# Cross attention of 128 queries over 12,544 keys: scores in sixteen 32x32 tiles, probabilities turned on VectorE, blocks of 1536 keys

## The chip, the cores and the metric

The kernel runs on one core of one Trainium2 chip. The metric is the device time of one execution, in microseconds, lower being better. The engines are called PE (TensorE, the matrix engine), DVE (VectorE), ACT (ScalarE), POOL (GpSimd) and SP (SyncE, which here only issues DMAs).

## The reference

One layer of a perceiver: cross attention from 128 rows of `x` (width 512) to 12,544 rows of a context (width 512), then a gated linear attention layer, then a mixture of 16 experts. Nearly all the work is in the first part, which is, cut to what matters:

```python
def _w8a8_linear(x, w, b):
    qx, sx = _dyn_quant(x)          # per row, round(x / s) within +-127
    qw, sw = _quant_weight(w)
    return jnp.einsum('bnc,oc->bno', qx, qw) * (sx * sw[:, 0]) + b

# B = 1, N = 128 queries, L = 12544 keys, C = 512, H = 16 heads, D = 32
q = _w8a8_linear(layernorm(x), wq, bq).reshape(B, N, H, D).transpose(0, 2, 1, 3)
k = (cond @ wk.T + bk).reshape(B, L, H, D).transpose(0, 2, 1, 3)
v = (cond @ wv.T + bv).reshape(B, L, H, D).transpose(0, 2, 1, 3)
scores = jnp.einsum('bhnd,bhld->bhnl', q, k) / sqrt(D) + mask[:, None]
o = jnp.einsum('bhnl,bhld->bhnd', jax.nn.softmax(scores, axis=-1), v)
x = x + _w8a8_linear(o.transpose(0, 2, 1, 3).reshape(B, N, C), wo, bo)
x = x + gla(layernorm(x)); x = x + experts(layernorm(x))
```

## The kernel before

The kernel is written engine by engine, with semaphores set by hand; the order of the calls in each engine's block is the order in which it works. There is no scheduler.

**Blocks.** The context is taken in 25 blocks of keys, the first of 256 and the others of 512. A block's context arrives transposed (channels on partitions) in `raw`. ACT copies it to `c_hi` in the matrix engine's rounded float32 format, and POOL subtracts to get the remainder `c_lo`. `project_keys` and `project_values` then form K and V with three products each (hi by hi, hi by lo, lo by hi), four chunks of channels each, which makes 12 matmuls of 512 columns into one bank. Four such groups give K of a block (one for each four heads), and four give V (one for each 128 keys).

**Scores.** K is kept as a rounded part and a remainder (`k_hi` by ACT, `k_lo` by DVE in `keys_lo`), and three DMAs for each four heads stack them, 96 rows high, in `k_stack`; `q_stack` holds the matching parts of q. `score_pair` issues one matmul of 96 rows by 512 columns for each of two heads. Queries are on partitions, keys along the free dimension.

**Softmax.** For each head of each block DVE's `mask_pair` adds the mask, negates, and takes a running minimum over the keys in one instruction (`neg_max` is its accumulator). ACT's `exponentials` then works out exp, with the sum of the row. The factor by which old results shrink is turned by PE once in each block (`rescale_turn`).

**Probabilities times V.** `turn` transposes 128x128 pieces of the probabilities through the matrix engine into banks `ps_t`; DVE (odd tiles, `keep`) and ACT (even tiles) copy them to `probT`. `apply` multiplies with V in four column tiles of 32 (one for each head of a group), 128 moving columns each, into `bank_o`. `fold` on DVE adds the block's result to `acc`.

**Order.** PE's block runs `period(p)`: for each q of the four groups of heads, it scores two heads of the next group, does half of a projection of K of block p + 1, turns two tiles, does the other half, scores the other two heads, half of V, turns two tiles, the other half of V, and applies the four tiles. A period in which all blocks have 512 keys is therefore four such steps. `last_period` has no projections. The tail after the last block (lines 630 on) is the inverse of the sums, the output projection, the gated linear attention and the experts.

## Time and profile before

| | us |
|---|---|
| median of three runs | 1112.01 (1109.4 to 1112.46) |
| span of the profiled execution | 1107.5 |
| PE busy in it | 1062.4 |
| DVE busy | 729.8 |
| ACT busy | 609.8 |
| POOL busy | 194.3 |

The span is the time from the first to the last recorded instruction. The profiled execution's own device time is its span and what lies around it; the profile gives 1107.5 us for the span, and the runs' median is 4.5 us more. An engine's busy time counts instructions in work, also where two of them overlap in its pipeline. Matmuls are recorded with their starts, and their ends are modelled, so that the distance between the starts of two matmuls says more about their cost than the length of either.

### The profile page before, as it was taken

To read this page: it belongs to the slowest core of one execution; us is meant where nothing else is said; L and a number is where in the kernel's file an instruction comes from. 1 tells how busy PE (TensorE), PEld (TensorE's weight loads), DVE (VectorE), ACT (ScalarE), POOL (GpSimd) and SP (SyncE) were. 2 spreads that over 40 slices of the span, in tenths; PEclk is the share of its full clock that TensorE was granted. 3 is DMA by queue.
4 is the path that set the end of the run, shared out by engine and by line. 5 is a ranking of instruction groups with operands and counts; after the bars stand their busy time and mean duration, and the time that the engine had idled before them with its cause. 6 is when DMAs were issued, how large, how long until landed. Compare 5 with 4: busy or idle time off the path is not lost.

```text
span 1107.5 us, 22937 instructions
## 1 busy us (share of the span) xinstructions
PE 1062.4 (96%) x8149; PEld 849.9 (77%) x8149; DVE 729.8 (66%) x1658; ACT 609.8 (55%) x1322; POOL 194.3 (18%) x129
## 2 busy tenths in 40 slices
PE   3699999999999999999999999999999999978998
PEld 3588888888888888888888888888888887745686
DVE  7466666666666666666666666666666667864896
ACT  2456555555555555555555555555555554554774
POOL 4111110110111011111101110110111010001396
PEclk9899999999999999999999999999999999999999
DMA  6687777678778767776886777677768766794292
GB/s 230 118 140 99 130 129 120 90 124 133 108 109 132 121 90 128 127 120 86 133 133 91 126 128 120 90 128 125 119 95 133 127 90 121 135 357 150 92 357 74
DMA packets 77612, 145.58 MB, mean 131 GB/s; under 512 B 7424, under 2 KB 27408, under 8 KB 74000
## 3 DMA queue, kind: packets, MB, share of 16 engines
q1 hardware_dynamic: 77584, 145.22, 72.3%
q8 instruction: 16, 0.26, 0.1%
q14 instruction: 12, 0.10, 0.0%
HBM read 67.07 MB, written 0.26 MB: 61 GB/s over the span
## 4 chain that ended last, share of the span: by engine, by line
PE 88%; DVE 4%; SPq 3%; DMA 3%; issue 1%; ACT 0%; POOLq 0%; POOL 0%; DVEq 0%; ACTq 0%
PE bank_k L439 24%; PE bank_v L453 23%; PE bank_t L487 14%; PE bank_s L473 9%; PE bank_o L503 8%; PE bank_s L731 4%; SPq L391 2%; PE bank_a L751 2%; PE bank_a L514 1%; DMA raw<-in_wo 1%; DMA ident<-in_eye 1%; SPq L386 1%; DMA q_stack<-q_lo 1%; DMA ids_sb<-in_expert_ids 1%; DVE prob L1048 1%
## 5 line engine op out<-in xcount | busy, mean ns | idle before, releaser
L790 ACT ACTIVATE prob<-prob,neg_max 128x512 f32<-128x512 f32 (+1 forms) x400 | 282.4, 707 | 293.4 <-DVE neg_max L1048 292.2
L1048 DVE CUSTOM_DVE_ANT_0 prob<-bank_s,mask_sb,neg_max 128x512 f32<-128x512 f32 (+1 forms) x394 | 274.6, 734 | 8.3 <-PE bank_s L473 8.3
L937 POOL TENSOR_TENSOR c_lo<-raw,c_hi 128x512 fp32r<-128x512 f32 (+1 forms) x100 | 125.3, 1264 | 773.9 <-ACT c_hi L772 773.9
L487 PE MATMUL bank_t<-ident,prob 128*128 128x128 f32 x1568 | 204.1, 273 | 1.4 <-ACT probT L796 1.3
L487 PEld LDWEIGHTS bank_t<-ident,prob 128*128 128x128 f32 x1568 | 183.4, 141 | 28.7 <-ACT probT L796 2.4
L439 PE MATMUL bank_k<-c_hi,wk_hi 128*128 128x512 f32 (+1 forms) x388 | 160.9, 415 | 15.1 <-POOL wk_lo L952 15.1
L1045 DVE TENSOR_TENSOR drop<-neg_max 128x2 f32<-128x2 f32 x199 | 43.7, 220 | 194.2 <-PE bank_s L473 193.1
L1064 DVE COPY probT<-bank_t 128x512 f32<-128x512 f32 x192 | 132.5, 690 | 56.9 <-PE bank_t L487 48.2
L453 PE MATMUL bank_v<-wv_hi,c_hi 128*128 128x512 f32 x388 | 161.0, 415 | 0.0
L453 PE MATMUL bank_v<-wv_hi,c_lo 128*128 128x512 f32 x388 | 153.4, 395 | 0.0
L439 PE MATMUL bank_k<-c_hi,wk_lo 128*128 128x512 f32 (+1 forms) x388 | 153.0, 394 | 0.0
L439 PE MATMUL bank_k<-c_lo,wk_hi 128*128 128x512 f32 (+1 forms) x388 | 152.8, 394 | 0.0
L453 PE MATMUL bank_v<-wv_lo,c_hi 128*128 128x512 f32 x388 | 152.7, 394 | 0.0
L473 PE MATMUL bank_s<-k_stack,q_stack 96*128 96x512 f32 (+1 forms) x394 | 133.8, 421 | 10.5 <-DMA q_stack<-q_lo 6.4
L796 ACT ACTIVATE probT<-bank_t 128x512 f32<-128x512 f32 x200 | 114.9, 576 | 2.8 <-PE bank_t L487 2.7
L1025 DVE TENSOR_TENSOR v_sb<-bank_v,bv_b 128x512 f32<-128x512 f32 x97 | 67.0, 691 | 67.7 <-PE bank_v L453 67.7
L503 PEld LDWEIGHTS bank_o<-probT,v_sb 128*32 128x32 f32 x3136 | 79.8, 110 | 37.0 <-issue 35.8
L503 PE MATMUL bank_o<-probT,v_sb 128*32 128x128 f32 x3136 | 107.9, 277 | 0.2
L781 ACT ACTIVATE k_hi<-bank_k,bk_c 128x512 fp32r<-128x512 f32 (+1 forms) x97 | 66.5, 685 | 65.3 <-PE bank_k L439 65.3
L439 PEld LDWEIGHTS bank_k<-c_hi,wk_hi 128*128 128x128 f32 x388 | 73.9, 191 | 28.2 <-ACT wv_hi L845 15.1
L473 PEld LDWEIGHTS bank_s<-k_stack,q_stack 96*128 96x128 f32 x394 | 66.9, 190 | 34.0 <-issue 14.3
L453 PEld LDWEIGHTS bank_v<-wv_hi,c_lo 128*128 128x128 f32 x388 | 72.7, 187 | 17.3
(252 smaller groups left out, 1193.2 us busy)
## 6 DMA issues: line engine op xcount, KB each, us to landing
k_stack<-k_hi SPq DMA_DIRECT2D x192, 256.0 KB, 5.9
raw<-in_ctx_rest SPq DMA_DIRECT2D x24, 1024.0 KB, 8.5
k_stack<-k_lo SPq DMA_DIRECT2D x96, 256.0 KB, 5.8
expert<-in_wg SPq DMA_DIRECT2D x16, 512.0 KB, 5.3
expert<-in_wu SPq DMA_DIRECT2D x16, 512.0 KB, 6.2
expert<-in_wd SPq DMA_DIRECT2D x16, 512.0 KB, 7.5
mask_sb<-in_mask SPq DMA_DIRECT2D x24, 256.0 KB, 6.7
v_sb<-in_wkT SPq DMA_DIRECT2D x1, 1024.0 KB, 6.7
```

Of the source, the lines that this page charges most:

```text
L439: mm = nc.tensor.matmul(keys_bank(s, g), a[:, c, g * P:(g + 1) * P], b[:, c, 0:width], start=(n == 0), stop=(n == 11))
L453: mm = nc.tensor.matmul(values_bank(s, t), a[:, c, t * P:(t + 1) * P], b[:, c, :], start=(n == 0), stop=(n == 11))
L473: nc.tensor.matmul(score_bank(s, HG * g + h)[:, 0:width], q_stack[:, h, g, :], k_stack[:, HG * g + h, 0:width], start=True, stop=True).the ...
L487: tr = nc.tensor.transpose(ps_t[t % 2][:, j * T:(j + 1) * T], prob[:, (HG * g + j) % SLOTS, t * P:(t + 1) * P], ident[:, :])
L503: mm = nc.tensor.matmul(bank["o"][j * D:(j + 1) * D, g * T:(g + 1) * T], v_sb[slot][:, t, h * D:(h + 1) * D], probT[:, t, j * T:(j + 1) * ...
L781: nc.scalar.activation(k_hi[g % 2][:, 0:width], keys_bank(s, g), ACT.Identity, bias=bk_c[:, g:g + 1]).then_inc(k_hi_ready, 1)
L790: nc.scalar.activation(at, at, ACT.Exp, bias=neg_max[slot][:, h:h + 1], scale=-1.0, accum_out=row_sum[slot][:, h:h + 1]).then_inc(prob_rea ...
L796: nc.scalar.activation(probT[:, t, :], ps_t[t % 2][:, :], ACT.Copy)\
L937: nc.gpsimd.tensor_tensor(c_lo[slot][:, c, 0:width], raw[slot][:, c, 0:width], c_hi[slot][:, c, 0:width].bitcast(F32), ALU.subtract)\
L1025: nc.vector.tensor_tensor(v_sb[slot][:, t, :], values_bank(s, t), bv_b[:, :], ALU.add)\
L1048: nc.vector.tensor_tensor_reduce(out=prob[:, h % SLOTS, 0:width], in0=score_bank(s, h)[:, 0:width], in1=mask_sb[slot][:, 0:width], scale=-1.0,
L1064: nc.vector.tensor_copy(probT[:, t, :], ps_t[1][:, :]).then_inc(kept_odd, 1)
```

## The change

The new kernel does the same arithmetic in another layout.

- Key blocks are of 1536 keys (three landings of 512, here called chunks); the first block is of 768 keys and the last of 1024, nine in all.
- Scores are formed in float32 from K as projected (no rounded part and remainder, no stacking, no DMA). A head has 32 rows of K, and each score matmul uses a 32x32 tile of the array. Four heads sit in the four row groups, and the keys of a block are cut in four quarters, one for each column group. One unit of work is then 32 queries by four heads: 16 matmuls of 384 columns, whose result has quarter i of the keys on partitions 32i to 32i + 31. There are 16 units in a block, and two of them make a pair; 72 pairs in all.
- The minimum over the keys now lies across partitions: DVE takes it for each quarter, PE turns the eight columns of a pair (`gather`), DVE reduces (`reduce_min`), PE spreads the result (`spread_min`), DVE copies it (`keep_max`), and only then can ACT's exponentials of the pair start.
- The probabilities are turned by DVE, in 32x32 squares (`turn`), with reads 4 elements apart; neither PE nor the copies to `probT` take part. V is formed with its keys in the matching order, so that the weights of its projection are read 4 elements apart.
- `apply` follows two pairs later: 12 tiles of keys by four heads, 64 moving columns each.
- Evictions of K and of V are ACT's, into rings (`k_ring`, `v_ring`); bv is added at the end. Projections are handed out by `groups_at`: 10 groups ahead of the loop, then three or four in each pair, two in pairs 56 to 63 and none in the last eight.
- `turn_factor` replaces `rescale_turn`, once in each block of 1536, with 64 small matmuls. The rounding of wo is spread over the last pairs (`wo_step`), and the tail's loads are issued during block 7 of 0 to 8.

The core of the diff:

```diff
+Q = 32
+NI = P // Q
+NT = T // Q
+HEADS = 4
+BLOCKS = 9
+UNITS = G * NT
+PAIRS = UNITS // 2
+ALL_UNITS = BLOCKS * UNITS
+ALL_PAIRS = BLOCKS * PAIRS
+COLS = 384
+TILES = 12
+V_SLOTS = 24
+K_PIECES = 17
+PROB_SLOTS = 3
+COLUMNS = UNITS * HEADS
+def groups_at(p):
+    first = (10, 14, 18, 22, 26, 29, 32, 35)
+    if p < 8:
+        return first[p]
+    if p < 56:
+        return 38 + 3 * (p - 8)
+    return min(ALL_GROUPS, 182 + 2 * (p - 56))
+                        a, b = ((hi, wv_hi), (hi, wv_lo), (lo, wv_hi))[m % 3]
+                        keys = a[:, cc, k - G:NI * width_of(c):width_of(c) // Q]
+                        mm = nc.tensor.matmul(to[:, :], keys, b[:, cc, :], start=(m == 0), stop=(m == 11))
...
+            def score(u):
+                s, g, t = u // UNITS, u % UNITS // NT, u % NT
+                chunks = chunks_of(s)
                 if t == 0:
+                    pe.wait_ge(kept, groups_before(chunks[-1]) + g + 1)
+                for r in range(HEADS):
+                    if u >= 1:
+                        pe.wait_ge(masked, HEADS * (u - 1) + r + 1)
+                    rows = slice(D * r, D * (r + 1))
+                    for i in range(NI):
+                        to = ps_head[r][Q * i:Q * (i + 1), :]
...
+                        else:
+                            first, step = RING[(s, g)]
+                            n = len(chunks)
+                            mm = nc.tensor.matmul(to[:, 0:P * n].rearrange("p (n k) -> p n k", n=n),
+                                                  q_sb[rows, g, Q * t:Q * (t + 1)],
+                                                  k_ring[rows, first:first + step * (n - 1) + 1:step,
+                                                         P * i:P * (i + 1)],
+                                                  start=True, stop=True, tile_position=(D * r, Q * i))
+                mm.then_inc(scored, 1)
...
+            def gather(p):
+                pe.wait_ge(masked, 2 * HEADS * (p + 1))
+                if p % PAIRS == 0 and p > 0:
+                    pe.wait_ge(scaled, 2 * (p // PAIRS))
+                nc.tensor.matmul(bank["a"][0:2 * HEADS, 0:P], nm_raw[p % 2][:, :], ident[:, :],
+                                 start=True, stop=True).then_inc(gathered, 1)
+            def spread_min(p):
+                pe.wait_ge(reduced, p + 1)
+                for i in range(NI):
+                    mm = nc.tensor.matmul(bank["a"][Q * i:Q * (i + 1), 256:256 + 2 * HEADS], nm_min[:, :],
+                                          ident[0:2 * HEADS, 0:2 * HEADS], start=True, stop=True,
+                                          tile_position=(0, Q * i))
+                mm.then_inc(spread, 1)
...
+            def turn_factor(s):
+                pe.wait_ge(factor_ready, s + 1)
+                turn_columns(factor, bank["a"]).then_inc(factor_turned, 1)
+            def apply(p):
+                s, g, half = p // PAIRS, p % PAIRS // 2, p % 2
+                pe.wait_ge(turned, 2 * HEADS * (p + 1))
-                for j in range(HG):
-                    h = HG * g + j
-                    mm = nc.tensor.matmul(bank["o"][j * D:(j + 1) * D, g * T:(g + 1) * T],
-                                          v_sb[slot][:, t, h * D:(h + 1) * D], probT[:, t, j * T:(j + 1) * T],
-                                          start=(t == 0), stop=(t == block_tiles(s) - 1),
-                                          tile_position=(0, j * D))
+                for j in range(tiles_of(s)):
+                    for r in range(HEADS):
+                        h = HEADS * g + r
+                        mm = nc.tensor.matmul(bank["o"][D * r:D * (r + 1), g * T + 2 * Q * half:g * T + 2 * Q * (half + 1)],
+                                              v_ring[:, (first + j) % V_SLOTS, h * D:(h + 1) * D],
+                                              probT[p % 2][:, r, j, :], start=(j == 0), stop=(j == tiles_of(s) - 1),
+                                              tile_position=(0, D * r))
+                mm.then_inc(applied, 1)
...
-                for q in range(G):
-                    s, g = (p, q + 1) if q < 3 else (p + 1, 0)
-                    score_pair(s, g, 0)
-                    project_keys(p + 1, q, 0)
-                    turn(p, q, 0)
-                    turn(p, q, 1)
-                    project_keys(p + 1, q, 1)
-                    score_pair(s, g, 2)
-                    project_values(p + 1, q, 0)
-                    if nt > 2:
-                        turn(p, q, 2)
-                        turn(p, q, 3)
-                    project_values(p + 1, q, 1)
-                    for t in range(nt):
-                        apply(p, q, t, parity)
-                if with_wo:
-                    pe.wait_ge(wo_scale_kept, 1)
-                rescale_turn(p)
...
+            for p in range(ALL_PAIRS):
+                todo = range(groups_at(p), groups_at(p + 1) if p + 1 < ALL_PAIRS else ALL_GROUPS)
+                score(2 * p)
+                for n in todo[0:1]:
+                    project(n, 0)
+                    project(n, 1)
+                if p % PAIRS == 0 and p > 0:
+                    turn_factor(p // PAIRS - 1)
+                if p >= 2:
+                    apply(p - 2)
+                score(2 * p + 1)
+                for n in todo[1:-1]:
+                    project(n, 0)
+                    project(n, 1)
+                for n in todo[1:][-1:]:
+                    project(n, 0)
+                gather(p)
+                for n in todo[1:][-1:]:
+                    project(n, 1)
+                spread_min(p)
...
+            def exponentials(u):
+                s, p = u // UNITS, u // 2
+                w = cols_of(s)
+                act.wait_ge(max_ready, p + 1)
+                for r in range(HEADS):
+                    n = HEADS * (u % UNITS) + r
+                    held = prob[u % PROB_SLOTS][:, r, 0:w]
+                    nc.scalar.activation(held, held, ACT.Exp, bias=neg_max[s % 2][:, n:n + 1], scale=-1.0,
+                                         accum_out=row_sum[s % 2][:, n:n + 1]).then_inc(prob_ready, 1)
...
+            def mask_unit(u):
+                s, t = u // UNITS, u % NT
+                w = cols_of(s)
+                dve.wait_ge(scored, u + 1)
+                for r in range(HEADS):
+                    n = HEADS * (u % UNITS) + r
+                    m = HEADS * (u % 2) + r
+                    if u >= PROB_SLOTS:
+                        dve.wait_ge(turned, HEADS * (u - PROB_SLOTS) + r + 1)
+                    nc.vector.tensor_tensor_reduce(out=prob[u % PROB_SLOTS][:, r, 0:w], in0=ps_head[r][:, 0:w],
+                                                   in1=mask_sb[:, t, 0:w], scale=-1.0,
+                                                   scalar=neg_max[1 - s % 2][:, n:n + 1], op0=ALU.add, op1=ALU.min,
+                                                   accum_out=nm_raw[u // 2 % 2][:, m:m + 1]).then_inc(masked, 1)
...
+            def turn(u, heads):
+                s, p = u // UNITS, u // 2
+                if u % 2 == 0 and heads[0] == 0 and p >= 2:
+                    dve.wait_ge(applied, p - 1)
+                for r in heads:
+                    dve.wait_ge(prob_ready, HEADS * u + r + 1)
+                    to = probT[p % 2][:, r, :, Q * (u % 2):Q * (u % 2 + 1)]
+                    held = prob[u % PROB_SLOTS][:, r, :]
...
+                    nc.vector.transpose(to[:, 0:4 * n, :].rearrange("p (n j) b -> p n j b", n=n),
+                                        held[:, 0:P * n].rearrange("p (n a j) -> p n j a", n=n, a=Q))\
+                      .then_inc(turned, 1)
+            def reduce_min(p):
+                dve.wait_ge(gathered, p + 1)
+                nc.vector.tensor_reduce(nm_min[:, :], bank["a"][0:2 * HEADS, 0:P].rearrange("m (i b) -> m b i", i=NI),
+                                        AX.X, ALU.min).then_inc(reduced, 1)
+            def keep_max(p):
+                s, n = p // PAIRS, 2 * HEADS * (p % PAIRS)
+                dve.wait_ge(spread, p + 1)
+                nc.vector.tensor_copy(neg_max[s % 2][:, n:n + 2 * HEADS], bank["a"][:, 256:256 + 2 * HEADS])\
+                  .then_inc(max_ready, 1)
...
+            for p in range(ALL_PAIRS):
+                s, q = p // PAIRS, p % PAIRS
+                if q == 0 and s >= 1:
+                    take_drop(s - 1)
+                mask_unit(2 * p)
+                if p >= 1:
+                    turn(2 * p - 2, (0, 1, 2, 3))
+                if q == 0 and s >= 1:
+                    rescale(s - 1)
+                mask_unit(2 * p + 1)
+                if q == 1 and s >= 1:
+                    fold(s - 1)
+                if p >= 1:
+                    turn(2 * p - 1, (0, 1))
+                reduce_min(p)
+                if p >= 1:
+                    turn(2 * p - 1, (2, 3))
+                keep_max(p)
...
```

Three places show how the order of the engines' work changes. The first is PE's row of instructions at one step of a block in the middle, before: the end of a V projection, the application, and the next step.

```order
L453 MATMUL bank_v<-wv_hi,c_lo 128x512
L503 MATMUL bank_o<-probT,v_sb 32x128 x16
L473 MATMUL bank_s<-k_stack,q_stack 128x512 x2
L439 MATMUL bank_k<-c_hi,wk_hi 128x512
L439 MATMUL bank_k<-c_lo,wk_hi 128x512
L439 MATMUL bank_k<-c_hi,wk_lo 128x512
L439 MATMUL bank_k<-c_hi,wk_hi 128x512
L439 MATMUL bank_k<-c_lo,wk_hi 128x512
L439 MATMUL bank_k<-c_hi,wk_lo 128x512
L487 MATMUL bank_t<-ident,prob 128x128 x8
```

The same engine in a pair of the new kernel, at the end of its first projection: line 459 is the projection (the names of buffers that share space read as the first of them), 537 is `apply`, 488 is `score`.

```order
L459 MATMUL bank_v<-c_lo_78,wk_hi 128x512
L459 MATMUL bank_v<-c_hi_74,wk_lo 128x512
L537 MATMUL bank_o<-probT_82,v_ring 32x64 x48
L488 MATMUL bank_s<-k_ring,q_sb 32x384 x8
L488 MATMUL bank_t<-k_ring,q_sb 32x384 x8
L459 MATMUL bank_k<-c_hi_74,wk_hi 128x512
```

The eight transposes have gone from the row, the application has 48 matmuls of half the width where it had 16, and the scores of four heads by 32 queries take 16 tile matmuls. Later in the same pair, still on PE, lines 500 and 506 are `gather` and `spread_min`:

```order
L459 MATMUL bank_v<-c_hi_74,wk_lo 128x512
L500 MATMUL bank_a<-ident,nm_raw_62 8x128
L459 MATMUL bank_v<-c_hi_74,wk_hi 128x512
L459 MATMUL bank_v<-c_lo_78,wk_hi 128x512
L459 MATMUL bank_v<-c_hi_74,wk_lo 128x512
L506 MATMUL bank_a<-ident,nm_min 32x8 x4
L488 MATMUL bank_s<-k_ring,q_sb 32x384 x8
L488 MATMUL bank_t<-k_ring,q_sb 32x384 x8
```

Half a projection (six matmuls, three of them shown) stands between the two, and the next pair's scores stand right behind the second. On DVE, a step before, where 1048 is `mask_pair`, 1064 `keep`, 1019 `keys_lo` and 1025 the addition of bv to V:

```order
L1064 COPY probT<-bank_t 128x512
L1045 TENSOR_TENSOR drop<-neg_max 128x2
L1048 ISA prob,neg_max<-bank_s,mask_sb,neg_max 128x512
L1048 ISA neg_max 128x1
L1048 ISA prob,neg_max<-bank_s,mask_sb,neg_max 128x512
L1048 ISA neg_max 128x1
L1019 SCALAR_TENSOR_TENSOR k_lo<-bank_k,bk_c,k_hi 128x512
L1064 COPY probT<-bank_t 128x512
L1025 TENSOR_TENSOR v_sb<-bank_v,bv_b 128x512
```

And in the new kernel, from the end of the first unit's transposes on (993 is `mask_unit`, 1013 `turn`, 1019 `reduce_min`, 1025 `keep_max`):

```order
L1013 STREAM_TRANSPOSE probT_81<-prob_84 128x12x32 x4
L993 ISA prob_84,nm_raw_62<-bank_s,mask_sb,neg_max_57 128x384
L993 ISA nm_raw_62 128x1
L993 ISA prob_84,nm_raw_62<-bank_s,mask_sb,neg_max_57 128x384
L993 ISA nm_raw_62 128x1
L993 ISA prob_84,nm_raw_62<-bank_t,mask_sb,neg_max_57 128x384
L993 ISA nm_raw_62 128x1
L993 ISA prob_84,nm_raw_62<-bank_t,mask_sb,neg_max_57 128x384
L993 ISA nm_raw_62 128x1
L1013 STREAM_TRANSPOSE probT_81<-prob_85 128x12x32 x2
L1019 TENSOR_REDUCE nm_min<-bank_a 8x32
L1013 STREAM_TRANSPOSE probT_81<-prob_85 128x12x32 x2
```

DVE's row no longer has copies of turned probabilities or work on K and V, and has four masks and four transposes for each unit in their place; the reduction of the gathered minima stands between the transposes.

## Rows read from the trace of the kernel before

**Rows 1.** The page: busy time by engine, and the chain that ended last by line.
```profile
PE 1062.4 (96%) x8149; PEld 849.9 (77%) x8149; DVE 729.8 (66%) x1658; ACT 609.8 (55%) x1322; POOL 194.3 (18%) x129
PE bank_k L439 24%; PE bank_v L453 23%; PE bank_t L487 14%; PE bank_s L473 9%; PE bank_o L503 8%; PE bank_s L731 4%; SPq L391 2%; PE bank_a L751 2%; PE bank_a L514 1%; DMA raw<-in_wo 1%; DMA ident<-in_eye 1%; SPq L386 1%; DMA q_stack<-q_lo 1%; DMA ids_sb<-in_expert_ids 1%; DVE prob L1048 1%
```

**Rows 2.** Windows by stage: window, length, busy and count by engine, clock, DMA share, GB/s.
```profile
46.30:961.20 914.90, 913.28 (x7317) 740.57 (x7315) 596.80 (x1449) 509.35 (x1170) 116.90 (x92) 1.00 0.74 117
961.20:983.40 22.20, 18.54 (x212) 13.03 (x209) 15.88 (x45) 17.68 (x39) 0.00 (x0) 0.92 1.06 326
983.40:1107.50 124.10, 111.55 (x512) 79.53 (x512) 89.55 (x112) 67.68 (x83) 58.59 (x17) 0.97 0.57 188
```

**Rows 3.** Timeline, PE, one step of a period: start, length, instruction, count.
```profile
508.30 0.29 PE L503 MATMUL bank_o<-probT,v_sb 128*32 128x128 f32 x4
508.52 0.74 PE L473 MATMUL bank_s<-k_stack,q_stack 96*128 96x512 f32 x2
509.10 0.40 PE L439 MATMUL bank_k<-c_hi,wk_hi 128*128 128x512 f32 x1
...
510.49 1.04 PE L487 MATMUL bank_t<-ident,prob 128*128 128x128 f32 x8
511.29 0.48 PE L439 MATMUL bank_k<-c_hi,wk_hi 128*128 128x512 f32 x1
...
516.65 0.40 PE L453 MATMUL bank_v<-wv_hi,c_lo 128*128 128x512 f32 x1
516.97 1.08 PE L503 MATMUL bank_o<-probT,v_sb 128*32 128x128 f32 x32
517.98 0.50 PE L473 MATMUL bank_s<-k_stack,q_stack 96*128 96x512 f32 x1
```

**Rows 4.** Timeline, PE, 507.50 to 507.54: column tiles of `apply` that start there.
```profile
507.51 0.32 PE L503 MATMUL bank_o<-probT,v_sb 128*32 128x128 f32 x4
```

**Rows 5.** Timeline, PE, the tail's row tiles (L694), and matmuls of few columns.
```profile
1010.24 0.38 PE L694 MATMUL bank_s<-t 32*128 32x128 f32 x2
1010.26 0.38 PE L694 MATMUL bank_t<-t 32*128 32x128 f32 x2
1010.46 0.28 PE L694 MATMUL bank_s<-t 32*128 32x128 f32 x2
...
1014.15 2.00 PE L701 MATMUL bank_k<-v_gla,at_sb 128*128 128x64 f32 x16 [1.26 <-POOL at_sb L962]
...
1029.65 1.06 PE L718 MATMUL bank_t<-gate_sb,xT 128*128 128x16 f32 x8 [0.78 <-DVE xT L1298]
```

**Rows 6.** Groups of DVE by shape: count, busy us, mean ns of one.
```profile
L1048 DVE CUSTOM_DVE_ANT_0 prob<-bank_s,mask_sb,neg_max 128x512 f32<-128x512 f32 x378 | 267.5, 745 | 0.0
L1064 DVE COPY probT<-bank_t 128x512 f32<-128x512 f32 x192 | 132.5, 690 | 56.9 <-PE bank_t L487 48.2
L1048 DVE CUSTOM_DVE_ANT_0 prob<-bank_s,mask_sb,neg_max 128x256 f32<-128x256 f32 x16 | 7.1, 478 | 8.3 <-PE bank_s L473 8.3
L1008 DVE TENSOR_SCALAR v_sb<-raw,col 128x512 f32<-128x512 f32 x4 | 4.5, 1181 | 0.0
L1095 DVE TENSOR_SCALAR raw<-raw 128x2048 f32<-128x2048 f32 x1 | 1.2, 1216 | 0.0
```

**Rows 7.** Timeline, DVE, the two masks of a pair.
```profile
509.89 0.74 DVE L1048 CUSTOM_DVE_ANT_0 prob<-bank_s,mask_sb,neg_max 128x512 f32<-128x512 f32 x1
...
510.56 0.74 DVE L1048 CUSTOM_DVE_ANT_0 prob<-bank_s,mask_sb,neg_max 128x512 f32<-128x512 f32 x1
```

**Rows 8.** Groups of ACT by shape: exponentials, and the evictions of K.
```profile
L790 ACT ACTIVATE prob<-prob,neg_max 128x512 f32<-128x512 f32 x384 | 274.4, 715 | 280.0 <-DVE neg_max L1048 279.2
L781 ACT ACTIVATE k_hi<-bank_k,bk_c 128x512 fp32r<-128x512 f32 x96 | 66.0, 687 | 63.6 <-PE bank_k L439 63.5
```

**Rows 9.** Timeline, PE: the first scores, and a wait in the tail.
```profile
41.95 0.79 PE L473 MATMUL bank_s<-k_stack,q_stack 96*128 96x256 f32 x2 [6.40 <-DMA q_stack<-q_lo]
...
997.49 1.55 PE L658 MATMUL bank_s<-xT,w_kg 128*16 128x128 f32 x8 [3.68 <-DMA ids_sb<-in_expert_ids]
```

1019 lines of the change are left out of this document (432 added, 587 removed), and 8 rows, old and new, of the table RING.

## The prediction

> **What bounds the kernel now.** I read the page first, then the chain of waits, then windows by stage, then one step of a middle period on PE and DVE. The page shows PE busy for 1062.4 of 1107.5 us, and the chain by line puts PE's projections at 47% of the span, its transposes at 14%, scores at 9% and applications at 8% [rows 1]. Windows by stage show that this is no mean over unlike stages. From 46.3 to 961.2 us, PE is busy for 913.28 of 914.90 us at full clock, DVE for 596.80 and ACT for 509.35 [rows 2]. Those 24 periods take 38.1 us each; three of them, 1536 keys, take 114.4. PE's own work sets the loop, so a change is worth what it takes from PE's row, as long as DVE and ACT keep up.
>
> In one step [rows 3] starts tell the costs. From one application (508.52 minus its 508.30 tail) to the next, a step is 517.98 - 508.52 = 9.46 us. Six projection matmuls take 510.49 - 509.10 = 1.39 us, 0.232 each. Eight records of transposes take 0.80, two score matmuls 0.58, and the application 1.0 (516.97 to 517.98). A step has 24 projections (5.56), so nearly 4 us of it are the things that this change touches.
>
> **The change, part by part, on PE.** A full pair of the new kernel is an eighth of 1536 keys.
> - Projections: 3 groups of 12, 36 x 0.232 = 8.34 us. The same count for the same keys as before; nothing gained, and nothing lost if weights read 4 elements apart load within 0.23 us (a rival below).
> - Scores: two units. A float32 matmul has two passes. The application's passes, 128 columns each, follow each other every 0.11 us in groups of four tiles (eight groups in 1.0 us, rows 3), so 384 columns are 0.32 us a pass and 0.64 for two, if all sixteen tiles run together. Four column tiles start within 0.04 us [rows 4], and four row tiles within about 0.03, the next four 0.2 later [rows 5]. For sixteen starts and the empty pipeline I add 0.2: 0.85 a unit, 1.7 a pair. Sixteen at once is not in the trace; the bound on the other side is four at once, 4 x 0.64 = 2.6 a unit and more.
> - Application: 12 key tiles by two passes are 24 groups of four tiles, 64 columns each. By columns, half of 0.11: 0.056 each, 1.3 us. The upper end is 0.11 each, 2.6 us, if something other than columns paces the groups. I take columns.
> - `gather` and `spread_min`: a few matmuls of 8 to 128 columns, 0.3 us.
> - Changes of tile shape: before the application the start comes 0.09 us later than 0.232 would have it (516.65 to 516.97), and 0.22 us pass between the last group (508.30) and the next scores, twice a group's 0.11. I take 0.17 for each of seven changes in a pair, 1.2 us. The lower end is 0.05 each.
> - Transposes through PE: gone, 16 records of 0.10 in a step before.
>
> The sum is 8.34 + 1.7 + 1.3 + 0.3 + 1.2 = 12.9 us (12.84). Eight pairs and 1.2 us for `turn_factor` are 104 us per 1536 keys, against 114.4.
>
> **DVE and ACT in a pair.** Two masks of 512 columns start 0.67 us apart [rows 7]; 256 columns are 0.267 shorter [rows 6], so 384 columns are 0.54 apart: 8 x 0.54 = 4.3. The 32x32 transposes are nowhere in the trace. The fastest float32 pass over SBUF is 1216 ns for 2048 columns, 0.23 us for 384; the slowest, 1181 for 512, 0.89 [rows 6]. I take the copy's rate, 690 for 512, which is 0.50: 8 x 0.50 = 4.0. With 0.5 for reductions and copies and 0.2 for fold, DVE has 9.0 us in a pair of 12.9. It becomes the bound when a transpose takes (12.9 - 5.0) / 8 = 1.0 us. ACT has 8 exponentials of at most 0.715 and 3 evictions of 0.687 [rows 8], 7.8 us, and sum read-outs and splits; per 1536 keys it had 63.7 us [rows 2] of which 48 exponentials and 12 evictions were 42.6, so all other things were 21, or 2.6 a pair, copies of transposes included. At most 10.4, below 12.9.
>
> The new wait is masks -> `gather` -> `reduce_min` -> `spread_min` -> `keep_max` -> exponentials. Behind `gather` on PE stand half a projection, 1.39 us, and then `spread_min`; behind that the next pair's scores, for which all of DVE waits. In a full pair the second unit's scores are followed by one and a half projections, 4.2 us, before `gather`; DVE has four masks (2.2) and two transposes (1.0) to do, so PE does not wait. Where a pair has two groups only (56 to 63), one half projection, 1.4 us, stands there; the four masks are late by some 0.9. In the last eight pairs nothing covers the chain: masks 4.3, two round trips and transposes, 7.0 us a pair.
>
> **Sum.** Pairs 8 to 55: 48 x 12.9 + 7 x 1.2 = 628. Pairs 0 to 3 have four groups and scores of two calls each, 14.5 each, 58; pairs 4 to 7, 11.7 each, 47. Pairs 56 to 63: (10.1 + 0.9) x 8 + 1 = 89. The last block: 8 x 7.0 and 9 for wo's rounding and turning, 65. The loop is 887 us. It starts at 42: the 6.40 us for stacked q [rows 9] goes, and two more groups of keys have to be formed. After the last pair 8.5 us for the last factor, two applications and the inverse. The tail took 124.10 [rows 2], and 3.68 of it waits for a load [rows 9] that now starts a block earlier: 120.4. In all 42 + 887 + 8.5 + 120.4 = 1058 us of span. The profiled execution of before had 1107.5, with about 4.5 to the median. So 49.6 less, and by the same difference **1062.5** on the runs' scale.
>
> **Where the skill speaks against it.** Four tiles of the application start within 0.04 us, about 0.01 apart [rows 4]; by these starts alone 96 passes of a pair need 1 us, less than the 1.3 taken. The Trainium skill, TensorE: Matmul & The Clock Gate, "Wait — 56ns, not 53.3ns?", says that starts never come closer than about 25 ns, however few the columns; by that, as an estimate, a pair's 96 passes need 2.4 us. That row speaks against it for starts inside a group of four; but for the mean, 32 starts in 1.0 us [rows 3], both hold, and its result is rival C. The matmuls of 64 and of 16 columns do not settle it: 2.00 us for sixteen and 1.06 for eight [rows 5] are both paced by full weight loads.
>
> **Rivals.**
> - **A, as forecast**, 46%. Own range 1040 to 1095, from shape changes at 0.10 and transposes at 0.9.
> - **B, much faster**, 8%. Shape changes cost 0.05 each, so 0.8 us less in 56 pairs, 45 us: about 1015. The 0.22 us after the application [rows 3] speaks against it.
> - **C, the application is paced by starts or weight loads, not by columns**, 16%. 24 groups at 0.109 are 2.6 us, 1.3 more in 64 covered pairs; 83 us, which makes it 1146: slower than before. For it: the same 0.11 in matmuls of 16 and 64 columns [rows 5]. Against it: those load 128 columns of weights, these 32.
> - **D, sixteen tiles don't run together**, 13%. It decides once a unit takes 0.85 + 49 / 128 = 1.23 us. Two sets of eight, 1.5 us a unit, give 128 x 0.65 = 83 us more, 1146; sets of four, 2.6 and more, give about 1290.
> - **E, DVE becomes the bound or strided reads cost**, 13%. Transposes at 1.2 us make pairs of DVE 14.6: 1.7 x 56 = 95 us more, 1158; at 0.89 they are hidden but the end's pairs grow, 1090. The other place is the weights of V, 4 elements apart: at 0.43 us for each of 98 groups of 12, 230 us more.
> - Others, 4%: a wait between rings, or a clock that drops in the last block (0.92 there before) [rows 2].
>
> In the row on DVE's reads the fastest and the slowest pass differ by nearly four times per element, both contiguous [rows 6]. The Trainium skill, Advanced Engine Details and Errata, "SBUF Cachelines", says that lines are 16 bytes and an access to a different line each time pays; by it both strided reads, of 16 bytes a step, are the worst case, and E is the result. No row here shows a strided read.
>
> **How the numbers follow.** The time is A's. The low end of the range, 1020, leaves out B; the high end, 1180, takes in C, D with eight at once and E's transposes, and leaves out D with four and E's weights, about 8 in 100. That leaves some 16 in 100 outside. A measurement of this kernel tells about 0.3% from no change. Faster: A and B, 0.54. Same: 0.05, from C and E, half as bad. Slower: the rest of C, D, E and others, 0.41.
>
> **What would show it.** In the new profile: projections with starts 0.23 apart, V's too; two score units of 0.85 or less, the starts of sixteen tiles inside 0.2; 48 applications in 1.3 (C: 2.6); transposes about 0.5 (E: over 1.0); PE busy nearly all the time in pairs 8 to 55, at 12.9 a pair; DVE near 70% there; idle of PE only from pair 56 on. The forecast is wrong if DVE is at over 95% in the middle, if PE waits before `gather` or `spread_min`, or if a pair's row on PE is above 14 us: at 49 / 64 = 0.77 us more in a pair the gain is gone.

## The result and the profile after

The changed kernel takes 1129.38 us (median of four runs, 1125.37 to 1130.36) against 1111.24 for the kernel before in the same comparison: a ratio of 1.0161, with a 95% interval of 1.0139 to 1.0184. It is slower by 1.6%, where 4.5% faster was forecast. The time lies inside the range of 1020 to 1180, but the change went the other way.

The page of the changed kernel, busy time and the chain by line, answers to [rows 1]:

```profile
span 1128.6 us, 37400 instructions
PE 1042.0 (92%) x16337; PEld 779.3 (69%) x16339; DVE 875.8 (78%) x2146; ACT 589.0 (52%) x1556; POOL 203.1 (18%) x129
PE bank_k L464 13%; PE bank_v L459 13%; PE bank_v L464 13%; PE bank_k L459 11%; PE bank_o L537 7%; PE bank_s L488 6%; DVE probT L1013 5%; DVE prob L993 4%; PE bank_t L488 3%; POOL expert_lo L942 3%; PE bank_s L731 2%; PE bank_a L500 2%; DMA mask_sb<-in_mask 1%; DMA raw<-in_ctx_rest 1%; SPq L378 1%
```

PE is busy 20 us less than before and the span is 21 us longer, so some 40 us of idle time are new. The last row shows something that the chain before did not have at all: `mask_sb` with its DMA, and SP's line 378, which issues it.

The windows by stage (columns as in [rows 2]), each cut at the end of a `spread_min`: pairs 8 to 55, pairs 56 to 63, the last block (pairs 64 to 71), what lies between it and the tail.

```profile
159.40:820.20 660.80, 646.95 (x10578) 485.83 (x10569) 542.56 (x1286) 359.96 (x991) 93.02 (x72) 0.97 0.12 38
820.20:915.60 95.40, 86.72 (x1699) 60.88 (x1689) 87.82 (x212) 51.77 (x150) 5.16 (x4) 0.96 0.09 26
915.60:994.20 78.60, 48.36 (x1316) 27.15 (x1291) 73.64 (x229) 35.63 (x132) 0.00 (x0) 0.59 0.41 136
994.20:1008.30 14.10, 8.73 (x387) 7.73 (x388) 7.97 (x18) 5.48 (x18) 0.00 (x0) 0.50 0.68 227
```

PE's granted clock is no longer full in the middle (0.97, against 1.00 in [rows 2]). In the last block DVE is busy for 73.64 of 78.60 us, and PE's clock there is 0.59.

Pair by pair, from the end of one `spread_min` to the end of the next, block 2 (pairs 16 to 23) reads 19.98, 12.95, 12.97, 12.57, 13.14, 12.76, 12.76 and 13.14 us, and blocks 1 to 6 are all like it. Seven of eight pairs are what was forecast, 12.9. The first pair of these blocks takes 19.4 to 21.0. What stands there is one row of DVE's timeline, at the start of block 2:

```profile
269.18 0.23 DVE L1030 TENSOR_TENSOR drop<-neg_max,neg_max 128x64 f32<-128x64 f32 x1
276.77 0.62 DVE L993 CUSTOM_DVE_ANT_0 prob<-bank_s,mask_sb,neg_max 128x384 f32<-128x384 f32 x1 [7.36 <-DMA mask_sb<-in_mask]
```

and two rows of SP's timeline (start, length from the first issue to the last, DMAs):

```profile
201.11 67.99 SPq L358 DMA_DIRECT2D raw<-in_ctx_rest  x3
269.15 8.52 SPq L378 DMA_DIRECT2D mask_sb<-in_mask  x16
```

DVE is ready for the new block's first mask at 269.4 and gets it 7.36 us later. SP issues the three context loads of a block in order, and the third waits for the last projection of the block (`projected`), at 268.77. The 16 mask DMAs are behind it in SP's program. Their own wait (`masked`) had ended earlier, for the half that is needed first by more than a pair (in the first run below it is issued at 248). The list of waits adds the seven places up (us in total, times, longest):

```profile
DVE prob L993 <- DMA mask_sb<-in_mask: 51.5, 7, 8.2
```

PE's scores wait for DVE's masks, and in blocks 1 and 6 PE stops in front of them, for 2.15 and 2.42 us. In blocks 2 to 5 it stops earlier. In PE's timeline at the start of block 2, 517 is the turned factor and 537 the application:

```profile
272.67 1.28 PE L517 MATMUL bank_a<-ident,factor 32*32 32x32 f32 x128
273.88 1.08 PE L537 MATMUL bank_o<-probT,v_ring 128*32 128x64 f32 x58
277.45 0.95 PE L537 MATMUL bank_o<-probT,v_ring 128*32 128x64 f32 x38 [2.49 <-issue]
```

The stop stands in the middle of the application, after 58 of its 96 passes, and no semaphore ends it ("issue"). The scores behind it start at 278.34, when the first mask (276.77 to 277.39) is already done. Right after the stop PE's granted clock falls to 0.50, the lower of its two levels (1.2 of 2.4 GHz). The window of these 6.8 us, and two projection matmuls in it:

```profile
277.90:284.70 6.80, 6.80 (x63) 4.18 (x52) 6.80 (x19) 0.00 (x0) 0.00 (x0) 0.50 0.07 16
```
```profile
281.09 0.63 PE L459 MATMUL bank_v<-c_lo,wk_hi 128*128 128x512 f32 x1
281.52 0.63 PE L459 MATMUL bank_v<-c_hi,wk_lo 128*128 128x512 f32 x1
```

They start 0.43 us apart, where 0.23 is usual, so these 6.8 us lose about 3.4. The clock falls so at all seven block starts from 1 to 7, for 6.8 us at six of them and 3.4 at the other, 44.4 in all.

### The profile page after: what moved, and what is told of

Its sections match the earlier page's. It is cut to its first block, busy times and chain, and to the rows that moved or that the text cites. A ratio compares the mean times of both kernels' runs of the same rounds, so it can differ in the third digit from the quotient of the medians.

```text
span 1128.6 us, 37400 instructions
## 1 busy us (share of the span) xinstructions
PE 1042.0 (92%) x16337; PEld 779.3 (69%) x16339; DVE 875.8 (78%) x2146; ACT 589.0 (52%) x1556; POOL 203.1 (18%) x129
## 4 chain that ended last, share of the span: by engine, by line
PE 77%; DVE 12%; POOL 3%; issue 3%; DMA 2%; SPq 2%; ACT 1%; POOLq 0%; DVEq 0%; ACTq 0%
PE bank_k L464 13%; PE bank_v L459 13%; PE bank_v L464 13%; PE bank_k L459 11%; PE bank_o L537 7%; PE bank_s L488 6%; DVE probT L1013 5%; DVE prob L993 4%; PE bank_t L488 3%; POOL expert_lo L942 3%; PE bank_s L731 2%; PE bank_a L500 2%; DMA mask_sb<-in_mask 1%; DMA raw<-in_ctx_rest 1%; SPq L378 1%
## 5 line engine op out<-in xcount | busy, mean ns | idle before, releaser
L1013 DVE STREAM_TRANSPOSE probT<-prob 128x384 f32<-128x384 f32 (+2 forms) x576 | 424.1, 780 | 0.9 <-ACT prob L805 0.9
L805 ACT ACTIVATE prob<-prob,neg_max 128x384 f32<-128x384 f32 (+2 forms) x576 | 329.0, 574 | 43.4 <-DVE neg_max L1025 43.4
L993 DVE CUSTOM_DVE_ANT_0 prob<-bank_s,mask_sb,neg_max 128x384 f32<-128x384 f32 (+2 forms) x288 | 155.7, 580 | 118.9 <-DMA mask_sb<-in_mask 51.5
L993 DVE CUSTOM_DVE_ANT_0 prob<-bank_t,mask_sb,neg_max 128x384 f32<-128x384 f32 (+2 forms) x288 | 155.6, 579 | 0.0
L488 PE MATMUL bank_t<-k_ring,q_sb 32*32 32x384 f32 (+1 forms) x2048 | 134.3, 517 | 0.0
L488 PE MATMUL bank_s<-k_ring,q_sb 32*32 32x384 f32 (+1 forms) x2048 | 120.3, 514 | 9.4 <-DVE nm_raw L993 6.7
L537 PE MATMUL bank_o<-probT,v_ring 128*32 128x64 f32 x6272 | 113.8, 231 | 11.7 <-issue 9.7
L537 PEld LDWEIGHTS bank_o<-probT,v_ring 128*32 128x32 f32 x6272 | 100.3, 117 | 34.8 <-issue 25.1
L805 ACT ACTIVATION_READ_ACCUMULATOR prob<-prob,neg_max 128x1 f32 x576 | 108.8, 189 | 0.0
L459 PE MATMUL bank_k<-c_hi,wk_hi 128*128 128x512 f32 (+1 forms) x200 | 83.7, 419 | 18.8 <-POOL wk_lo L925 16.6
L459 PE MATMUL bank_v<-c_hi,wk_hi 128*128 128x512 f32 (+1 forms) x200 | 89.1, 445 | 0.0
```

The lines of the kernel that those rows point to most:

```text
L459: mm = nc.tensor.matmul(to[:, 0:w], a[:, cc, k * P:(k + 1) * P], b[:, cc, 0:w], start=(m == 0), stop=(m == 11))
L488: mm = nc.tensor.matmul(to[:, 0:P * n].rearrange("p (n k) -> p n k", n=n), q_sb[rows, g, Q * t:Q * (t + 1)], k_ring[rows, first:first + st ...
L537: mm = nc.tensor.matmul(bank["o"][D * r:D * (r + 1), g * T + 2 * Q * half:g * T + 2 * Q * (half + 1)], v_ring[:, (first + j) % V_SLOTS, h ...
L805: nc.scalar.activation(held, held, ACT.Exp, bias=neg_max[s % 2][:, n:n + 1], scale=-1.0, accum_out=row_sum[s % 2][:, n:n + 1]).then_inc(pr ...
L993: nc.vector.tensor_tensor_reduce(out=prob[u % PROB_SLOTS][:, r, 0:w], in0=ps_head[r][:, 0:w], in1=mask_sb[:, t, 0:w], scale=-1.0, scalar=n ...
L1013: nc.vector.transpose(to[:, 0:4 * n, :].rearrange("p (n j) b -> p n j b", n=n), held[:, 0:P * n].rearrange("p (n a j) -> p n j a", n=n, a=Q))\
```

## The experiments

### The masks, ahead of the last context load

```diff
-                for c in range(2, NB):
-                    if groups_at(PAIRS * s) < groups_before(c - 1) <= groups_at(PAIRS * (s + 1))\
-                            or (s == 0 and groups_before(c - 1) <= groups_at(0)):
-                        load_ctx(c)
+                cs = [c for c in range(2, NB)
+                      if groups_at(PAIRS * s) < groups_before(c - 1) <= groups_at(PAIRS * (s + 1))
+                      or (s == 0 and groups_before(c - 1) <= groups_at(0))]
+                for c in cs[:-1]:
+                    load_ctx(c)
                 if s + 1 < BLOCKS:
                     for half in range(2):
                         load_mask(s + 1, half)
+                for c in cs[-1:]:
+                    load_ctx(c)
```

> The changed kernel with SP's order altered in one place: in each block the 16 mask DMAs are issued ahead of the last context load, where they stood behind it. Theory (SP's order): the masks are late by 7.4 us at seven block starts because they queue behind a context load that waits for the block's last projection. With the order altered, DVE's wait for masks is nearly nothing, the first pair of a block takes about 14 us instead of 19.5 to 21, and the time falls by 7 x 5.9 = 41 us, to about 1088, faster than the kernel before. Rival (the masks' own cost): the buffer comes free only with the last block's masks and sixteen small DMAs take 8.5 us to issue, so half of the wait or more stays; time 1105 or above.

Measured: 1105.98 us, ratio to the kernel before 0.9959 (0.9944 to 0.9974). That is 23 us less than the changed kernel. SP's timeline of this run:

```profile
231.06 0.33 SPq L358 DMA_DIRECT2D raw<-in_ctx_rest  x1
248.39 16.56 SPq L378 DMA_DIRECT2D mask_sb<-in_mask  x16
265.52 0.35 SPq L358 DMA_DIRECT2D raw<-in_ctx_rest  x1
```

The masks are issued from 248.39 on, and DVE's list of waits has no row for them any more. So the cause is the order on SP, as the theory says, and the masks' own cost is nothing. The time is near the rival's 1105 all the same, though the wait that the rival wants to stay is gone, because the size was not 5.9 us a block: the first pair of a block now takes 15.4 to 15.7 us in most middle blocks, not 14 (16.53 and 17.48 in two). The spans differ by 27 us, the medians by 23. With the wait gone, something else is left there.

Windows of pairs 8 to 63, first of the changed kernel, then of this run, show on PE where the 27 us were:

```profile
159.40:915.60 756.20, 733.67 (x12260) 546.71 (x12251) 630.38 (x1498) 411.73 (x1140) 98.18 (x76) 0.97 0.12 36
```
```profile
159.50:888.60 729.10, 712.26 (x12258) 536.05 (x12246) 632.13 (x1498) 411.69 (x1140) 98.24 (x76) 1.00 0.11 37
```

PE's idle time fell by only 5.7 us (22.5 to 16.8). The other 21.4 are busy time, for the same matmuls: with the masks ahead the clock stands at 0.50 for 6.8 us in these pairs, not 44.4, and half of the difference is 18.8 us. The 6.8 are 3.4 us each in the two long first pairs. So the late masks cost time chiefly through the clock. How they lengthen the stops in the application (2.1 to 2.5 us in blocks 2 to 5, 1.4 to 1.8 here) is not shown.

### No mask loads after block 1

```diff
-                if s + 1 < BLOCKS:
+                if s == 0:
                     for half in range(2):
                         load_mask(s + 1, half)
```

> The changed kernel, which leaves out the mask loads of blocks 2 to 8 (their masks are those of block 1, which hold the same zeros). It bounds what all mask loads of these blocks can cost. Theory (SP's order): six of the seven waits go, that of block 1 stays, so about 1129 - 6 x 5.9 = 1094 us, a wait more than with the masks issued ahead. Rival: the pairs at the block starts stay long without any mask load (the turned factor and fold would be the cause), and the time stays above 1115.

Measured: 1109.28 us, ratio 0.9989 (0.9972 to 1.0005). Block 1's first pair is still 19.8 us, and block 2's on are 15.3 to 17.8, as with the masks ahead. Leaving the loads out is worth no more than issuing them in time. The remaining 2.8 us over a usual pair are not the masks'.

### Transposes that read neighbours

```diff
-                                        held[:, 0:P * n].rearrange("p (n a j) -> p n j a", n=n, a=Q))\
+                                        held[:, 0:P * n].rearrange("p (n j a) -> p n j a", n=n, a=Q))\
```

> As with the masks ahead, and DVE's transposes read 32 neighbouring elements where they read elements 4 apart, so the probabilities of a block meet other keys' values: the result is another one, the work is the same in count. Theory: the strided read is what makes a transpose of 384 columns 0.80 us instead of the copy's rate, 0.50; then its start-to-start falls to 0.50 or less, nothing changes in the covered pairs, and the last eight pairs, where DVE is always busy, lose 8 x 8 x 0.2 = 13 us. Rival: 0.80 is the transpose's own rate of two cycles an element, whatever it reads; time as with the masks ahead.

Measured: 1093.63 us, 12 less than with the masks ahead. The groups of DVE, first of the changed kernel, then of this one:

```profile
L1013 DVE STREAM_TRANSPOSE probT<-prob 128x384 f32<-128x384 f32 x448 | 364.9, 864 | 0.0
```
```profile
L1016 DVE STREAM_TRANSPOSE probT<-prob 128x384 f32<-128x384 f32 x448 | 224.0, 546 | 0.0
```

The same squares cost 864 ns when they read 4 elements apart and 546 when they read neighbours. In the covered pairs nothing changed (12.96, 12.97, 12.57, ...). The last eight pairs took 66.4 us against 78.3. The theory holds, and the value lies only where DVE sets the pace.

### V's weights from neighbours

```diff
-                        keys = a[:, cc, k - G:NI * width_of(c):width_of(c) // Q]
+                        keys = a[:, cc, (k - G) * P:(k - G + 1) * P]
```

> As with the masks ahead, and the projection of V loads its weights from neighbouring elements instead of elements 4 apart, so V's rows stand in another order than the probabilities: the result is another one. In the changed kernel these loads are recorded at 308 ns against 192 to 206 for K's, and V's matmuls start 0.2345 us apart where K's start 0.2315 apart. Theory: the longer load lies behind the 512 columns of the matmul before, and only 1176 x 0.003 = 4 us come back. Rival: the strided load also costs at the start of each group, and 10 us or more come back.

Measured: 1084.63 us, 21 less than with the masks ahead (14 by the two profiled spans). The theory fell: 4 us had been expected of it. Weight loads of V (line 464; 467 in this run), of the changed kernel and of this one:

```profile
L464 PEld LDWEIGHTS bank_v<-wv_lo,c_hi 128*128 128x128 f32 x196 | 61.4, 313 | 0.2
```
```profile
L467 PEld LDWEIGHTS bank_v<-wv_lo,c_hi 128*128 128x128 f32 x196 | 36.9, 188 | 6.1
```

Most of the longer load lies behind the matmul ahead of it, but not all. Over some 630 neighbouring starts of V's matmuls in the middle the mean was 0.2352 us, and 0.2297 with neighbours. The first step after another shape of matmul shows the rest. In PE's timeline of the changed kernel, V after scores, and K after scores:

```profile
183.85 0.55 PE L488 MATMUL bank_s<-k_ring,q_sb 32*32 32x384 f32 x8
184.72 0.63 PE L464 MATMUL bank_k<-wv_hi,c_hi 128*128 128x512 f32 x1
185.19 0.40 PE L464 MATMUL bank_k<-wv_lo,c_hi 128*128 128x512 f32 x1
...
180.08 0.50 PE L459 MATMUL bank_v<-c_hi,wk_hi 128*128 128x512 f32 x1
180.41 0.39 PE L459 MATMUL bank_v<-c_lo,wk_hi 128*128 128x512 f32 x1
```

0.47 us against 0.33. There is no matmul of 512 columns in front to hide the load. On average it is 0.125 at each of 1.5 such places in a pair; with 18 times 0.0055 the pair loses 0.29 us. The pairs show 0.32: over a block's last seven, 12.90 on average with the strided loads, 12.58 without. Pairs 1 to 63 together took 17.7 us less.

### Keys in runs of 32

The strides can be had out of both places at once if the quarters are cut otherwise: of every 128 keys, partition quarter i of the scores gets the 32 from 32i on. V's weights and the transposes then read neighbours, and the spread lies in the scores' moving reads and in the mask loads.

```diff
+                            keys = k_ring[rows, first:first + step * (n - 1) + 1:step, :]\
+                                .rearrange("p n (j i a) -> p i n j a", i=NI, a=Q)
+                            mm = nc.tensor.matmul(to[:, 0:P * n].rearrange("p (n j a) -> p n j a", n=n, a=Q),
+                                                  q_sb[rows, g, Q * t:Q * (t + 1)], keys[:, i],
...
+                                     src.rearrange("b (j i a) -> b i j a", i=NI, a=Q)[:, i]).then_inc(mask_landed[half], 16)
```

> The whole computation, with the masks ahead, and the key order chosen so that neither V's weights nor the transposes read 4 elements apart: partition quarter i of a score holds, of every 128 keys, the 32 from 32i on. The spread is moved to the scores' moving reads (12 runs of 32 elements) and to the mask loads. Theory: both gains add, 12 us from the transposes in the last block and 14 to 20 from V's weight loads, less an overlap of a few, so 1106 - 30 = about 1076, 3% below the kernel before. Rival: score matmuls that read in runs of 32, or mask DMAs in pieces of 128 bytes, take back 10 us or more: a score unit above 0.87 us or a DVE wait for masks again, and 1085 or above.

Measured: 1070.73 us, ratio 0.9647 (0.9621 to 0.9672). Both gains add up, and the reads in runs of 32 cost nothing that shows: usual pairs take 12.55 us, and DVE has no wait for masks.

### The factor in four matmuls

```diff
-                turn_columns(factor, bank["a"]).then_inc(factor_turned, 1)
+                for g in range(G):
+                    mm = nc.tensor.matmul(bank["a"][:, g * T:(g + 1) * T], factor[:, g:g + 1].to_broadcast([P, P]),
+                                          ident[:, :], start=True, stop=True)
+                mm.then_inc(factor_turned, 1)
```

> The masks ahead, and the turned factor formed by 4 matmuls of 128x128 where there were 64 small ones; which leaves the right factors out, so the result is another one. With the masks ahead, the first pair of a block still takes 15.5 us against 12.8 for the others: 1.2 of it is the 64 matmuls, and 1.6 a pause of PE in the middle of the following application that no semaphore ends. Theory (instruction supply): 128 passes of the factor and 96 of the application are issued faster than instructions arrive, so the pause goes with the factor's matmuls, the first pair takes 13.0 to 13.3, and 7 to 8 x 2.4 = 17 to 19 us go. Rival: the pause belongs to the application or to the block's start and stays; then 8 x 0.9 = 7 us go.

Measured: 1080.90 us, ratio 0.9728 (0.9713 to 0.9743), 25 less than with the masks ahead, more than expected. PE's timeline at the start of block 2 with the masks ahead:

```profile
269.42 1.28 PE L520 MATMUL bank_a<-ident,factor 32*32 32x32 f32 x128
270.63 1.08 PE L540 MATMUL bank_o<-probT,v_ring 128*32 128x64 f32 x58
273.28 0.76 PE L540 MATMUL bank_o<-probT,v_ring 128*32 128x64 f32 x38 [1.56 <-issue]
```

With the factor in four matmuls, PE's list of waits has no row of "issue" left in this part, and the first pair of each middle block takes 13.48 us where it took 15.4 to 17.5. The pause belongs to the run of 128 and 96 small passes, not to the block's start. Part of the 25 us is the clock again: it stays at 1.00 through pairs 8 to 63, where the run with the masks ahead had 6.8 us at 0.50.

### Is the pause the context load's?

```diff
                 for c in cs[-1:]:
+                    if s >= 1:
+                        sp.wait_ge(masked, HEADS * (UNITS * (s + 1) + 2))
                     load_ctx(c)
```

> As with the keys in 32s, and the context load of 1 MB that is issued at a block's start waits until two units of the block are masked, so that it no longer runs while PE takes the factor's and the application's small matmuls. Theory (burst outruns supply, whatever else runs): the pauses stay, 1071. Rival (instructions come by DMA and stand behind the load): with the load moved the pauses go, the first pair of a block takes 14.0 instead of 15.5, and the time is 1058 to 1062.

Measured: 1072.45 us, ratio 0.9634 (0.9609 to 0.9658): the same as with the keys in 32s. The load is issued at 273.64 and the pause stands where it stood, ahead of it:

```profile
265.50 1.08 PE L544 MATMUL bank_o<-probT,v_ring 128*32 128x64 f32 x58
268.68 0.98 PE L544 MATMUL bank_o<-probT,v_ring 128*32 128x64 f32 x38 [2.10 <-issue]
```

So it isn't a collision with the 1 MB load. That instructions are supplied more slowly than a burst of small matmuls takes them fits all of this. The profile doesn't name such a wait, but it shows the queue that brings the instructions, before and after the change (packets, MB, share):

```profile
q8 instruction: 16, 0.26, 0.1%
```
```profile
q8 instruction: 128, 2.10, 0.8%
```

These are packets of 16 KB. With the keys in 32s, one is under way from 262.43 to 263.43, at the start of block 2, and PE stops from 263.35 to 264.86:

```profile
264.86 0.76 PE L542 MATMUL bank_o<-probT,v_ring 128*32 128x64 f32 x38 [1.51 <-issue]
```

In the eight runs that keep the 128 passes there are 55 such stops of over 0.5 us in blocks 1 to 7, and each ends 1.2 to 1.6 us after the transfer of a q8 packet has ended. The place of a stop is the same in these runs, but another in each block (after 58, 70, 81 and 93 passes in blocks 2 to 5). Both speak for the supply of instructions.

### A version with few small matmuls

```diff
+                for t in range(NT):
+                    rows = slice(Q * t, Q * (t + 1))
+                    wide = drop[rows, :].rearrange("p (g t r) -> p t g r", g=G, t=NT)[:, t]
+                    ins = nc.scalar.activation(factor_w[rows, :, :].rearrange("p g (r d) -> p g r d", r=HEADS),
+                                               wide.unsqueeze(3).to_broadcast([Q, G, HEADS, D]), ACT.Exp)
...
+                for g in range(G):
+                    mm = nc.tensor.transpose(bank["a"][:, g * T:(g + 1) * T], factor_w[:, g, :], ident[:, :])
```

> The whole computation, as with the keys in 32s, and ACT writes the factors 32 wide (four more instructions in a block) so that PE turns them with 4 transposes of 128x128 where it had 64 small matmuls. Theory (a burst of small matmuls outruns PE's supply of instructions): the pauses in the application at a block's start go, as they did with the factor in four matmuls; the first pair of a block takes 13.3 us instead of 15.5, 9 x 2.2 = 20 us less, about 1051. Rival: the 2.4 us that ACT now needs ahead of the exponentials delay the transposes and so PE; half of the gain or more is lost, 1060 or above.

Measured: 1051.20 us (1047.68 to 1053.73), ratio 0.9450 (0.9429 to 0.9472), the fastest of all and 5.5% below the kernel before. PE's timeline at the start of block 2, and ACT's price for it:

```profile
258.08 0.60 PE L531 MATMUL bank_a<-ident,factor_w 128*128 128x128 f32 x4
258.61 1.55 PE L545 MATMUL bank_o<-probT,v_ring 128*32 128x64 f32 x96
```
```profile
255.06 2.53 ACT L824 ACTIVATE factor_w<-drop 32x512 f32<-32x512 f32 x4
```

The 96 passes run through. The first pair of blocks 2 to 6 takes 13.08 us, and ACT's 2.5 us cost PE nothing there. At the last block's start they do:

```profile
851.12 0.86 PE L531 MATMUL bank_a<-ident,factor_w 128*128 128x128 f32 x4 [2.61 <-ACT factor_w L824]
```

### PE kept busy in the last block

```diff
+            def keep_busy(n):
+                for _ in range(n):
+                    nc.tensor.matmul(bank["v"][:, 0:P], ident[:, :], ident[:, :], start=True, stop=True)
...
+                if p >= ALL_PAIRS - PAIRS and p not in (68, 69):
+                    pe.wait_ge(kept, ALL_GROUPS)
+                    keep_busy(12)
                 gather(p)
```

> As with the keys in 32s, and in the last block, where the granted clock was 0.55, extra 128x128 matmuls of the identity into a free bank keep PE busy while it would wait. Theory: DVE sets the last eight pairs, so a higher clock shortens only the links of the chain that are PE's (scores, gather, spread) and the 17 us from the last pair to the tail, which were run at 0.50: some 3 to 5 us less than with the keys in 32s. Rival: the extra matmuls stand in front of work that DVE waits for, and the time is the same or up to 5 us more.

The run has six to eight more such matmuls ahead of the last spreads and of the last factor, and four behind each of the last two applications. Measured: 1083.78 us, ratio 0.9757 (0.9735 to 0.9779), 13 more than with the keys in 32s. The window of the last block in this run:

```profile
870.30:945.60 75.30, 63.15 (x1485) 46.02 (x1460) 61.47 (x228) 35.64 (x132) 0.00 (x0) 0.84 0.45 146
```

and of the kernel with the keys in 32s:

```profile
865.10:934.40 69.30, 46.14 (x1319) 25.52 (x1293) 61.11 (x228) 35.67 (x132) 0.00 (x0) 0.61 0.45 148
```

The clock rose from 0.61 to 0.84, and the block took 6 us longer with the same work on DVE (61 us): DVE waits longer for PE, behind the extra matmuls, as the rival says, though the run lost more than its 5 us. Behind the block nothing was gained either (135.4 us to the end, against 134.6). Another 5.2 us were lost before this block, where nothing was altered. There the clock stood at 0.50 for 3.4 us at four places (pair 1 and three block starts), and at one place with the keys in 32s; at about 1.7 us each, the three more make up the loss. Why the clock falls at one block start and not at another is open.

## Why the prediction was wrong, step by step

- **What bounds the kernel**: right. PE set the middle before, and PE's row sets the pairs after.
- **Scores, sixteen tiles at once** (0.85 us a unit): right. From a unit's first start to the next matmul it is 0.87 us (183.85 to 184.72), and the sixteen tiles of a pass start within 0.12. Rival D is out.
- **Application** (1.3 us, by columns): nearly right, and rival C is out. 96 passes go from 318.58 to 320.06, 1.48 us; the timeline of the changed kernel has them in a pair of block 2:

```profile
318.58 1.55 PE L537 MATMUL bank_o<-probT,v_ring 128*32 128x64 f32 x96
320.06 0.55 PE L488 MATMUL bank_s<-k_ring,q_sb 32*32 32x384 f32 x8
```

  By starts of 0.11 for each group of four, as in [rows 3], it would have been 2.6. The start-to-start floor of about 25 ns of the Trainium skill (TensorE: Matmul & The Clock Gate, "Wait — 56ns, not 53.3ns?") does not hold across four column tiles here: 1.48 us over 96 is 15 ns.
- **A full pair** (12.9 us): 12.90 on average over a block's last seven pairs. The number is right, but not each of its parts: 0.32 of it is V's strided loads, which were set to zero. All other parts together are 12.58, 0.26 less than the sum, although scores and application are a little more, so the changes of shape cost less than the 0.17 they were given. That the two errors cancel is luck.
- **Strided weights of V** ("nothing lost if weights load within 0.23 us"): this condition was the wrong one. The load is hidden in the row of its own kind and shows at every change of shape. It was a place of rival E, priced there at 230 us or nothing; it measured 18 to 21.
- **Transposes** (0.50 us): mis-sized. They take 0.80 from start to start; 0.50 is what neighbours cost. Hidden in the middle, as said; in the last block, 65 us were forecast and 78.6 measured, of which 12 are the stride. The sum also took the masks of this block at 384 columns (4.3 us a pair), where it has 256; with that put right the forecast would be lower still. The Trainium skill (Advanced Engine Details and Errata, "SBUF Cachelines") says that an access to another 16-byte line each time pays. Here it is 864 against 546 ns on DVE, and 313 against 188 ns for a weight load.
- **The new wait on `gather`**: right, in the blocks' last seven pairs PE does not wait for it while pairs are full.
- **The step that failed, the blocks' start.** The sum priced a block's start at 1.2 us for the factor (8 x 12.9 + 1.2) and named no other wait there. Measured were 6.5 to 8.1 us over a usual pair, and with that pairs 8 to 55 took 660.8 us for 628 (the sum counts seven factors there, and there are six). In block 2 the 7.1 us over are 1.2 for the factor, 2.5 of PE's stop in the application and some 3.4 at half clock. The prediction went through the changed kernel's PE and DVE and through the queues that it removes (the stacked keys), but not through SP's new order, in which one mask buffer is refilled by DMAs that stand behind a load tied to the last projection. Before, masks came in two buffers, one block ahead. Here DVE's first mask waits 6.7 to 8.2 us for them at seven block starts. Putting the masks ahead gives 23 us back, enough for the sign: with that alone the new layout is at 0.9959. Nor did the sum price what a stop of PE at such a place does to its clock; the prediction names a falling clock only among the others, for the last block.
- **The factor** (1.2 us): its 128 passes do take 1.2 (272.67 to 273.88), but the following application pauses, and with four matmuls 25 us come back in all, 14 more than 9 x 1.2. The pause was not in the sum.
- **The tail and the start**: 120.3 us for 120.4, and 44.8 for 42. Right and nearly right. What lies between the last block and the tail took 14.1 us for 8.5, at half the clock. Pairs 0 to 7 took 114.6 us for 105; why is not worked out beyond the 2 us that V's weights have in it.

Together, the difference from the forecast is 67 us on the runs' scale and 71 in the spans. By stages the 71 are 2.8 at the start, 9.7 in pairs 0 to 7, 32.8 in pairs 8 to 55, 6.3 in pairs 56 to 63, 13.6 in the last block and 5.7 behind it. By causes, the experiments gave back 23 (masks), 21 (V's weights), 12 (transposes) and 14 (what the factor's 128 passes cost beyond their 1.2). These are 70, but they must not be read as a full account: the first and the last of them have the clock in common, the start and the end are in none, and the changes of shape go the other way.

## What to carry to other kernels

When a change enlarges blocks and moves loads, walk SP's program in order as well: for each DMA, which wait stands ahead of it, when that wait ends, and who needs what is behind it. A load that is free to go must not stand behind one that is tied to the end of a block. And a long weight load that is hidden in a run of equal matmuls shows at each change of shape, so price it per change, not per matmul. Last, a wait of 2 us on PE can cost more than it lasts: look at the granted clock behind it, and compare PE's busy time for the same matmuls, before calling the rest of PE's row unchanged.

## What the runs showed of the hardware

- Sixteen 32x32 tiles run float32 matmuls at once: 16 of 384 columns, two passes, in 0.87 us.
- Reading 4 elements apart cost a 32x32 transpose on DVE 864 ns for 384 columns instead of 546, and a 128x128 weight load 308 to 313 ns instead of 188. A moving read in runs of 32 elements cost nothing that could be seen.
- Some 220 small matmul passes in a row (128 of 32 columns, then 96 of 64) stop PE for 0.6 to 2.5 us, at the same instruction in each of these runs, whether or not a load runs, and PE goes on 1.2 to 1.6 us after a 16 KB packet of the instruction queue has landed. With 8 passes instead of the 128 the pause is gone.
- At the block starts of the changed kernel, behind stops of 1.1 to 2.5 us on PE, the granted clock was 0.50 for 3.4 or 6.8 us, and projection matmuls started 0.43 us apart instead of 0.23.
